# The softmax sums of a transformer layer: key blocks added on GpSimd ahead of TensorE's products with ones

## The edit

GpSimd adds the four key blocks of each head in 32 bits, in three instructions per group: the first 64 queries see only block 0 and need no sum, the other 192 get blocks 1, 2 and 3 added. Two of the instructions stand ahead of the edge tiles of the next group, the third behind them. TensorE then multiplies ones with 64 columns of the probabilities and 192 columns of the sum for each head. Two small tiles used in the feed-forward part move into another tile's space.

```diff
--- before.py
+++ after.py
@@ -374,6 +374,7 @@
         edge = sb("edge", [P, PER_KV], F32)
         edge_diag = [sb(f"edge_diag{s}", [P, PER_KV, 2, 2 * SLOT], F16) for s in range(2)]
         bias = sb("bias", [P, TILES, PER_KV, N_CHUNKS], F16)
+        presum = sb("presum", [P, PER_KV, T - SLOT], F32)
         sum_turned = sb("sum_turned", [P, T], F32)
         inv_turned = sb("inv_turned", [P, T // 32], F32)
         row_inv = sb("row_inv", [P, T], F32)
@@ -388,8 +389,6 @@
         scales = sb("scales_in_sbuf", [P, IT * (2 * GROUPS + NT)], F32)
         SCALES = IT * (2 * GROUPS + NT)
         GU_SCALES = IT * 2 * GROUPS
-        sums_hi = sb("sums_hi", [P, T], F16)
-        sums = sb("sums", [P, T], F16)
         slot_w = 3 * HID
         pair_slots = [space[:, s * 2 * slot_w:(s + 1) * 2 * slot_w]
                       for space, s in ((slot_space, 0), (w_space, 3), (x_space, 2), (w_space, 0), (w_space, 1), (x_space, 0), (x_space, 1))]
@@ -402,6 +401,7 @@
         silu, hidden = ([view(k_stack, (2 * a + n) * 2 * T, T, F32) for n in range(2)] for a in range(2))
         final_part = [view(k_stack, (4 + 2 * n) * 2 * T, 2 * T, F32) for n in range(2)]
         resid_part = final_part[0]
+        sums_hi, sums = (view(k_stack, (12 + n) * T, T, F16) for n in range(2))
         scale_size, scale_max = view(rope_stage, 0, SCALES, F32), view(rope_stage, 2 * SCALES, 2 * IT + NT, F32)
         hs = [[view(rope_stage, (HALVES * a + n) * T, T, F16) for n in range(HALVES)] for a in range(2)]
 
@@ -450,6 +450,7 @@
         out_proj, resid_added, resid_out, resid_pool = sem("out_proj"), sem("resid_added"), sem("resid_out"), sem("resid_pool")
         var_done, rstd_done, normed_act, normed_dve = sem("var_done"), sem("rstd_done"), sem("normed_act"), sem("normed_dve")
         centre_set, ident_set, resid_scaled = sem("centre_set"), sem("ident_set"), sem("resid_scaled")
+        summed = sem("summed")
         picked, placed = sem("picked"), sem("placed")
         turned, x1_hi, x1_lo = sem("turned"), sem("x1_hi"), sem("x1_lo")
         sums_done, sums_hi_set, sums_set = sem("sums_done"), sem("sums_hi_set"), sem("sums_set")
@@ -709,6 +710,15 @@
             pool.wait_ge(const_in, 64)
             edges(0)
             rotate(FIRST_ROPES - 1)
+            def sum_keys(g, b):
+
+                pool.wait_ge(exp_done, g * UNITS + 3 + b)
+                wait(pool, pv_done, g)
+                wait(pool, summed, 3 * g + b - 1)
+                part = presum[:, :, SLOT * (b - 1):]
+                before = probs[g % 2][:, :, SLOT:T] if b == 1 else part
+                nc.gpsimd.tensor_tensor(part, before, probs[g % 2][:, :, KEY_AT[b]:KEY_AT[b + 1]], ALU.add).then_inc(summed, 1)
+
             for g in range(KV_HEADS):
                 for tile in turned_beside(g):
                     rotate(ROPE_AT[tile])
@@ -718,8 +728,11 @@
                     low_o(g - 1)
                 if g == 1:
                     multiply_sz()
+                for b in (1, 2):
+                    sum_keys(g, b)
                 if g + 1 < KV_HEADS:
                     edges(g + 1)
+                sum_keys(g, 3)
                 if g == RESID_FROM + TILES + 1:
                     pool.wait_ge(resid_in, 16 * TILES)
                     part = y[:, TILES - 1, 0:512]
@@ -1087,13 +1100,20 @@
                                                     start=(b == 0), stop=True, skip_group_check=True)
                     return last
 
+                def key_sums(to):
+                    pe.wait_ge(summed, 3 * (g + 1))
+                    for j in range(PER_KV):
+                        for cols, source in ((slice(0, SLOT), probs[g % 2][:, j, 0:SLOT]), (slice(SLOT, T), presum[:, j, :])):
+                            last = nc.tensor.matmul(to[32 * j:32 * j + 32, cols], ones[:, :], source, start=True, stop=True, skip_group_check=True)
+                    return last
+
                 if g == KV_HEADS - 1:
                     pe.wait_ge(bias_in, 2 * KV_HEADS)
-                    over_keys(last_sums, lambda b: ones[:, :]).then_inc(sums_ready, 1)
+                    key_sums(last_sums).then_inc(sums_ready, 1)
                     over_keys(o_psum, lambda b: v[:, b, HD * g:HD * (g + 1)]).then_inc(pv_done, 1)
                 else:
                     over_keys(o_psum, lambda b: v[:, b, HD * g:HD * (g + 1)])
-                    over_keys(sum_psum, lambda b: ones[:, :]).then_inc(pv_done, 1)
+                    key_sums(sum_psum).then_inc(pv_done, 1)
 
             def output(n, tiles):
                 t, h = divmod(n, 2)
```

## The computation

```python
scores = jnp.einsum('bhqd,bhkd->bhqk', q, k) / math.sqrt(HEAD_DIM)   # 32 heads, 8 kv heads, HEAD_DIM 32
...
final = jnp.where(allowed, scores, NEG)
attn = jax.nn.softmax(final, axis=-1)
out = jnp.einsum('bhqk,bhkd->bhqd', attn, v)
...
x = _layernorm(x + _L0_attn_ref(x, ...), axis=-1)
x = _layernorm(x + _L0_ffn_ref(x, ...), axis=-1)      # silu(x @ gate) * (x @ up) @ down, weights int32 less zero point, times scale
```

## Baseline

| | before |
|---|---|
| time, median of 3 runs (lowest to highest) | 327.32 us (325.15 to 327.95) |
| time of the profiled execution; its span on the slowest core | 324.62 us; 322.8 us |
| PE, DVE, ACT, POOL busy | 91%, 79%, 70%, 47% of the span |
| POOL busy from 103 to 112 us, from 112 to 121 us | 3.55 of 9 us, 4.85 of 9 us |
| DVE busy in the same stretches | 8.45 of 9 us, 8.58 of 9 us |
| DMA engines' busy share in the slices from 137 to 282 us | nine tenths or more |
| PE waits for DMA of weights, in all | 2.7 us, 4 times |

### Its profile

The page is one execution under the profiler, slowest core; times in us unless marked ns, Lnnn a source line. Parts: engine busy times, 40 slices in busy tenths (PEclk is TensorE's granted clock), DMA queues, the critical chain, the costliest instruction groups (busy, mean ns, idle before and its releaser), DMA issues.

```text
span 322.8 us, 7197 instructions; the slowest of 8 cores (315.2 to 322.8 us)
## 1 busy us (share of the span) xinstructions
PE 294.2 (91%) x2739; PEld 227.6 (71%) x2739; DVE 255.0 (79%) x535; ACT 224.4 (70%) x503; POOL 152.6 (47%) x162
## 2 busy tenths in 40 slices
PE   6795999988997989998999999999799999999990
PEld 2342877866774646454887888888688888888880
DVE  2677698667999998937787887888688878888885
ACT  4645426263578785314698898998688989898892
POOL 4011471353545444206707865847456565656323
PEclk9997899999999999999999999999999999999997
DMA  7999554225665566799999999999999999600003
GB/s 188 300 328 308 118 150 97 67 58 119 181 204 159 95 172 104 152 193 194 195 189 197 199 176 204 188 180 189 190 202 185 197 199 192 138 4 2 1 2 130
DMA packets 18642, 51.20 MB, mean 159 GB/s; under 512 B 2264, under 2 KB 9336, under 8 KB 16760
## 3 DMA queue, kind: packets, MB, share of 16 engines
q0 software_dynamic: 2016, 22.02, 38.9%
q1 hardware_dynamic: 16160, 27.41, 30.8%
q10 hardware_dynamic: 432, 1.31, 1.4%
HBM read 69.98 MB, written 2.78 MB: 225 GB/s over the span
## 4 chain that ended last, share of the span: by engine, by line
PE 44%; DMA 33%; DVE 9%; SPq 5%; POOL 4%; issue 2%; ACT 1%; POOLq 0%; DVEq 0%; ACTq 0%
DMA w_space<-w 14%; DMA x_space<-w 13%; PE bank L1241 11%; PE bank L958 11%; PE bank L1256 9%; PE bank L1086 4%; DMA ident32s<-ident 4%; SPq L538 3%; DVE chunk_max L1350 2%; PE bank L1041 2%; PE bank L1067 2%; DMA q_stack<-q_turned 1%; PE bank L1053 1%; SPq L531 1%; DVE left L1366 1%
## 5 line engine op out<-in xcount | busy, mean ns | idle before, releaser
L1528 DVE TENSOR_TENSOR bank<-bank,scales_in_sbuf 128x512 f32<-128x512 f32 x173 | 120.1, 698 | 28.0 <-PE bank L1241 21.7
L919 ACT ACTIVATE bank<-bank,scales_in_sbuf 128x256 f32<-128x256 f32 x318 | 129.0, 444 | 18.5 <-PE bank L1241 7.2
L1241 PE MATMUL bank<-q_stack,w_space 128*128 128x256 f16 x384 | 53.0, 272 | 2.5 <-DMA w_space<-w 2.5
L1241 PE MATMUL bank<-q_stack,x_space 128*128 128x256 f16 x384 | 52.9, 273 | 0.4 <-DMA x_space<-w 0.2
L958 PE MATMUL bank<-x_space,w_space 128*128 128x256 f16 (+1 forms) x240 | 38.4, 303 | 5.2 <-DVE w_space L1309 5.1
L1241 PEld LDWEIGHTS bank<-q_stack,w_space 128*128 128x128 f16 x384 | 37.0, 98 | 7.9 <-issue 3.3
L1241 PEld LDWEIGHTS bank<-q_stack,x_space 128*128 128x128 f16 x384 | 37.0, 98 | 5.7 <-issue 0.5
L753 POOL CAST rope_stage<-k_stack 128x256 f16<-128x256 f32 x28 | 11.1, 395 | 61.6 <-PE bank L1256 44.0
L865 ACT ACTIVATE x_space<-bank 128x512 f32<-128x512 f32 (+2 forms) x48 | 24.7, 525 | 19.1 <-PE bank L1070 11.2
L958 PEld LDWEIGHTS bank<-x_space,w_space 128*128 128x128 f16 x240 | 23.0, 100 | 19.1 <-DVE x_space L1315 5.6
L1256 PE MATMUL bank<-rope_stage,w_space 128*128 128x256 f16 x192 | 27.7, 273 | 0.0
(11 more groups left out here) (134 smaller groups left out, 500.5 us busy)
## 6 DMA issues: line engine op xcount, KB each, us to landing
w_space<-w POOLq DMA_DIRECT2D x6, 1536.0 KB, 22.6
x_space<-w POOLq DMA_DIRECT2D x6, 1536.0 KB, 27.4
w_in<-z_rows SPq DMA_DIRECT2D x14, 512.0 KB, 31.5
w_in<-woT SPq DMA_DIRECT2D x8, 512.0 KB, 6.1
slot_space<-w POOLq DMA_DIRECT2D x2, 1536.0 KB, 18.6
w_in<-w_late SPq DMA_DIRECT2D x8, 320.0 KB, 10.4
x_space<-xT SPq DMA_DIRECT2D x8, 256.0 KB, 6.2
w_in<-w_first SPq DMA_DIRECT2D x8, 192.0 KB, 6.8
```

The source lines that it names most:

```text
L919: last = nc.scalar.activation(part, part, ACT.Copy, scale=by[:, half:half + 1])
L1241: last = nc.tensor.matmul(halves[chain(i)][:, half, :], weights(i)[:, half * HID + g * P:half * HID + (g + 1) * P], x1s[a][:, g, :], start ...
L1528: nc.vector.tensor_tensor(halves[b], halves[b], over_tokens(by), ALU.mult).then_inc(dve_took, 1)
```

## On the chip

Change in run time: +3.6%.

The changed kernel takes 337.5 us (median of 4 runs, 336.8 to 339.6) against 327.6 us before: a ratio of 1.036, 95% interval 1.030 to 1.042.

A forecast was written before the change was run, and what follows sets the result against it. TensorE and VectorE were taken to share the path around the change. Attention ending some 1 us later (4.5 us of waits minus 3.6 us gained) plus 3.5 us for late weight loads made 4.5 us: 331.8 us, between 326.5 and 337.5 us.

The forecast's parts named there:

- What the shorter products bring: TensorE's products with ones in attention: 1.25 us per group falls to 0.8 us, gaining 0.45 us per group, 3.6 us over eight.
- The wait for the sums: TensorE waits for GpSimd's sums in attention: 1.2 us in each of groups 4 to 6, 0.3 in 1 to 3, about 4.5.
- The late weight loads: GpSimd issues weight loads 1 and 2 6.5 us later, behind the last group's third sum; 3.5 us remain in the feed-forward stage.
- The rival named in the prediction: TensorE never waits, load 0 hides the late issue: 3.6 us gained, 323.7 us; faster by over 1% was given 0.12.

## Looking back

### Why the prediction was wrong

Forecast were 331.8 us (326.5 to 337.5 us), 4.5 us more than before; measured were 337.5 us, 9.9 us more. The direction was right, the size forecast was less than half of it. The part that failed is the attention part, whose end is taken as the start of GpSimd's addition of the residual: it was to end 1 us later, and it ended 9.8 us later (155.3 against 145.5 us, means of 8 cores in one execution each). Such ends and the times behind them are doubtful by 2 to 3 us, as the two executions differ by 14.7 us where the medians differ by 9.9 us.

**The main cause.** The additions take GpSimd about 4 us in each of 8 groups (32.4 us in all on the slowest core), and what stands behind them in GpSimd's queue comes later by that. With the additions replaced by writes of the same length, read by nobody and waited for by nobody on TensorE, the kernel took 334.5 us; without any of them it took 322.6 us. These 12 us are the price of the occupation of GpSimd alone, late loads of weights included; 7.6 us of them lie in the attention part (148.3 against 140.7 us). The road is in the chain of waits: the addition, then the rotary part behind it in GpSimd's queue, then ScalarE, which waits for that part (10.6 us in all with the writes, 3.8 us without; 6.8 us in the changed kernel, 3.3 us before), then the exponentials, then TensorE. With the same writes moved behind the rotary part ScalarE's wait fell from 10.6 to 6.2 us, attention ended 2.5 us earlier, and the time was 333.1 us, a step that the intervals do not separate from 334.5 us. Of the other 5.1 us about half, 2.5 us, lie in one stage, which grew from 8.7 to 11.2 us and in which GpSimd pauses only once, for 0.53 us; 0.7 us were there before the first write; how the rest comes about is not shown.

**What the shorter products bring: right, and sized too low.** Forecast were 3.6 us, from 1.25 us for a group's products with ones before and 0.8 us after. With the short products and no additions, attention ended 4.8 us earlier and the kernel took 322.6 us against 327.0 us beside it. One group's products take 1.38 us before, with the three instructions that the forecast left out, and 0.60 us after. Eight times that difference would be 6.2 us; why attention gained 4.8 us of it is not shown.

**The wait for the sums: the step that failed.** The prediction priced the additions by what TensorE waits for their result: 4.5 us. This wait exists: with the writes in place of additions, waiting for them moved the end of attention from 148.3 to 151.8 us, 3.5 us. In the changed kernel it is mostly hidden under other waits, and only 0.3 to 1.1 us of it show. But the prediction took it to be all that the additions cost in the attention part. It counted GpSimd's work in one stage without a rotary part, found room, and did not ask who stands behind the additions in its queue. The shares of the page hide this: GpSimd was busy 47% of the span before, but 6.24 of 9 us in the stage from 94 to 103 us (engines in the order PE, PEld, DVE, ACT, POOL), and another 4 us do not fit in there.

```profile
94.00:103.00 9.00, 7.38 (x107) 4.75 (x107) 8.79 (x30) 7.77 (x14) 6.24 (x7) 1.00 0.53 151
```

**A cause that the prediction did not have: VectorE is held.** While a GpSimd addition reads two operands in the SBUF, the on-chip memory that holds the tiles, a VectorE instruction with two operands in the SBUF stands still until it ends (one began at 108.31 us during an addition that ended at 109.31 us, and ended at 109.46 us): VectorE's last row for the bias of the turned scores took 1.15 us (median) instead of 0.28 us, and TensorE's wait for it rose from 2.0 to 10.4 us in the attention part. VectorE's reductions from PSUM, the memory that TensorE writes, kept their 0.68 us. With writes in place of the additions the row took 0.28 us again. Without the wait for the sums this is worth 5.5 us (340.0 against 334.5 us, TensorE not waiting for sums in either; the intervals are apart). On top of the wait for the sums the attention parts of two executions differ by 3.5 us (155.3 against 151.8 us), but the time moved only from 337.5 to 336.1 us, and the intervals of the two ratios overlap. The two waits overlap in time as well, and taking one away brings the other out: TensorE then waited 6.3 us for the writes and 1.6 us for the bias, in place of 0.3 and 10.4 us. The Trainium skill says on the page "SBUF — State Buffer", section "Who interferes with whom", that a VectorE instruction with two SBUF inputs contends with a GpSimd instruction that reads the SBUF, and not with one that only writes it. The runs agree in both halves: 1.15 us against additions, 0.28 us against writes.

**The late weight loads: right.** Forecast were an issue 6.5 us later (the rows that it names give 6.2 us) and 3.5 us of time. With loads 1 and 2 issued ahead of the last additions they went out 6.5 us earlier, the part behind attention took 175.3 instead of 178.6 us, 3.3 us less, and the kernel 335.4 instead of 337.5 us, where the intervals of the ratios overlap.

**The sum**, in the attention part: 145.5 us before, less 4.8 us for the products, plus 7.6 us for the occupied GpSimd, plus 3.5 us for the wait for the sums, plus 3.5 us for the held VectorE, is 155.3 us. It must come out, since each term is the difference of two of these runs, and the split depends on the order in which the causes are added. With the held VectorE added ahead of the wait for the sums it is worth 5.8 us (154.1 against 148.3 us), and the wait 1.2 us. Behind attention 4.9 us are lost between the two profiled executions, of which 3.3 us are the late loads. The others are not shown by a run of their own. The granted clock of TensorE from 165 to 300 us, 1.00 on every core before and 0.95 to 0.99 after, fits with it; with the loads ahead of the additions it was 0.99 to 1.00, so some of what the late loads cost may go by way of the clock.

The rival named in the prediction, that TensorE never waits and the gain stays (323.7 us), is what the run without additions came to, 322.6 us. It needed additions that cost GpSimd nothing.

### What to carry to other kernels

Work that is moved to an engine with a low average load is priced by the stage, not by the span: add up that engine's work in each stage, and look at what stands behind the new work in its queue and who waits for that, not only at who waits for the new result. A wait list shows the wait that ended last; take one wait away and the next appears, so causes that overlap have to be tested in pairs (with and without the read, with and without the wait). A GpSimd addition that reads the SBUF also holds the VectorE instructions with two SBUF operands that meet it (1.15 us in place of 0.28 us here), and this is to be laid beside VectorE's own chain before the move.

### What the runs showed of the hardware

The addition of 768, 512 and 256 columns of 32 bits took 1.81, 1.30 and 0.73 us on GpSimd, 2.4 ns a column in the longest and 2.9 ns in the shortest; from the shortest to the longest it is 2.1 ns for each further column. The prediction had estimated 1.6, 1.1 and 0.7 us from rows with other operands. The Trainium skill, "GPSIMD Engine Reference", section "2.1 Instruction dispatch", gives about 2.5 cycles an element as the floor with two inputs. At the 1.2 GHz of the same page's specifications that is an estimate of 2.1 ns. The trace agrees for each further column; a whole addition lies above it by some 0.2 us.

The hold goes the other way round too. The third addition of group 6, of 256 columns, took 1.71 us in place of 0.72 us (from 130.84 us, core 7). A VectorE product with two operands in the SBUF (line 1413) had begun before it, at 129.90 us, and ran until 131.96 us. With writes in place of the additions, a GpSimd product for the rotary part took 1.67 us in place of 0.72 us where it met the same VectorE product (97.31 us, core 7).

Behind a long wait TensorE's clock was lower, so that the products there took longer too. Two products of the same 384 columns after, the second behind a wait of 2.71 us:

```profile
91.68 0.32 PE L1080 MATMUL bank<-q_stack,k_stack 128*128 128x384 f16 x1
...
103.56 0.48 PE L1080 MATMUL bank<-q_stack,k_stack 128*128 128x384 f16 x1 [2.71 <-ACT x_space L878]
```

The stretches around them, and the 2 us in which the products were slow (us, then busy time and number of instructions of each engine, granted clock, DMA share, GB/s):

```profile
90.00:100.00 10.00, 9.02 (x109) 6.39 (x107) 9.79 (x33) 5.90 (x11) 7.80 (x9) 1.00 0.28 88
100.00:110.00 10.00, 5.70 (x39) 3.12 (x41) 9.19 (x27) 6.80 (x12) 8.19 (x7) 0.83 0.60 152
104.00:106.00 2.00, 2.00 (x8) 0.73 (x5) 1.36 (x6) 1.29 (x3) 1.66 (x2) 0.50 0.81 240
```

With the engine busy 9.02 of 10 us the granted clock was 1.00, which is the level of 2.4 GHz; in the next stretch, where it was busy 5.70 us, it was 0.83. From 104 to 106 us, right behind the wait, it was 0.50, the level of 1.2 GHz. Before, on its slowest core, none of the stretches from 74 to 121 us was below 1.00. The lower clock fits with PE being busy for 302.0 us after, against 294.2 us, with fewer columns to take. Not all of that lies in the attention part: in the stretch from 165 to 300 us the slowest core was granted 0.97 after and 1.00 before.
